# Weight transposes of a deformable convolution by halves of the array's rows, and taps on the zero border left out

**Profiler page.** The page is one execution under the profiler, slowest core; times in us unless marked ns, Lnnn a source line. Parts: engine busy times, 40 slices in busy tenths (PEclk is TensorE's granted clock), DMA queues, the critical chain, the costliest instruction groups (busy, mean ns, idle before and its releaser), DMA issues.

```text
span 309.2 us, 5008 instructions
## 1 busy us (share of the span) xinstructions
PE 273.2 (88%) x1712; PEld 239.6 (77%) x1712; DVE 206.3 (67%) x426; ACT 177.0 (57%) x334; POOL 133.6 (43%) x189
## 2 busy tenths in 40 slices
PE   2999999799999989998998989998899976999900
PEld 2768787699989889997998889997777755777700
DVE  3798666688998899759878788785253625006184
ACT  2549654688866968977789777882043006321052
POOL 8350376376666858777657966503000000000031
PEclk9999999999999999999999999999999997999985
DMA  7900966844333332333323333200000000000006
GB/s 248 330 3 3 302 202 183 271 126 136 116 114 106 113 88 77 103 107 108 108 64 106 104 103 111 83 0 2 0 0 2 0 0 0 0 2 0 2 36 243
DMA packets 25031, 28.60 MB, mean 93 GB/s; under 512 B 2461, under 2 KB 22541, under 8 KB 25000
## 3 DMA queue, kind: packets, MB, share of 16 engines
q1 hardware_dynamic: 24496, 26.98, 27.2%
q10 hardware_dynamic: 504, 1.24, 1.2%
HBM read 19.87 MB, written 6.78 MB: 86 GB/s over the span
## 4 chain that ended last, share of the span: by engine, by line
PE 71%; DVE 16%; ACT 8%; issue 2%; DMA 1%; ACTq 0%
PE PS L683 23%; PE PS L571 10%; PE PS L534 9%; PE PS L607 5%; PE PS L589 4%; PE PS L608 4%; PE PS L609 4%; PE PS L591 4%; PE PS L590 4%; DVE slo L1179 3%; DVE st L1081 2%; ACT vhi L847 2%; DVE vlo L1186 2%; ACT shi L840 2%; DVE xb L1279 2%
## 5 line engine op out<-in xcount | busy, mean ns | idle before, releaser
L453 POOL TENSOR_TENSOR vt<-rowm,hat 128x1026 f32<-128x1026 f32 x36 | 70.8, 1968 | 37.5 <-PE PS L571 36.8
L1179 DVE TENSOR_TENSOR slo<-PS,shi 114x512 fp32r<-114x512 f32 x72 | 53.6, 751 | 12.8 <-ACT shi L840 12.6
L1186 DVE TENSOR_TENSOR vlo<-PS,vhi 128x576 fp32r<-128x576 f32 (+2 forms) x84 | 50.3, 619 | 13.0 <-ACT vhi L847 13.0
L840 ACT ACTIVATE shi<-PS 114x512 fp32r<-114x512 f32 x72 | 46.3, 652 | 20.0 <-PE PS L571 19.7
L571 PE MATMUL PS<-ident,vt 128*114 128x128 f32 x324 | 47.4, 275 | 1.4 <-DVE nsm L1032 0.7
L847 ACT ACTIVATE vhi<-PS 128x576 fp32r<-128x576 f32 (+2 forms) x84 | 44.0, 546 | 7.4 <-PE PS L591 5.1
L589 PE MATMUL PS<-shi,patch 114*128 114x288 f32 x136 | 43.8, 322 | 1.9 <-DVE omh L1329 1.5
L607 PE MATMUL PS<-vhi,wdhi 128*128 128x256 f32 x144 | 43.0, 299 | 2.1 <-ACT xb L854 2.0
L683 PE MATMUL PS<-xhi,q 128*128 128x512 f32 x144 | 39.6, 422 | 4.2 <-ACT xhi L915 4.2
L473 POOL TENSOR_TENSOR xb<-xb,xs 128x512 f32<-128x512 f32 x3 | 3.7, 1274 | 87.3 <-ACT xb L920 87.3
L591 PE MATMUL PS<-shi,patch 114*128 114x288 f32 x136 | 40.8, 300 | 0.0
(11 more groups left out here) (146 smaller groups left out, 438.4 us busy)
## 6 DMA issues: line engine op xcount, KB each, us to landing
patch<-xt SPq DMA_DIRECT2D x136, 114.0 KB
xt<-xtt SPq DMA_DIRECT2D x4, 1024.0 KB, 7.1
xs<-in_x SPq DMA_DIRECT2D x3, 512.0 KB, 7.4
out<-xb SPq DMA_DIRECT2D x6, 256.0 KB, 2.3
wraw<-in_L_conv_w SPq DMA_DIRECT2D x2, 576.0 KB, 9.0
omr<-omr SPq DMA_DIRECT2D x8, 128.0 KB, 4.2
wd_raw<-in_L_conv_weight ACTq DMA_DIRECT2D x1, 576.0 KB, 6.5
xs<-in_x SPq DMA_DIRECT2D x2, 256.0 KB, 4.2
```

The source lines that it names most:

```text
L453: g.tensor_tensor(vt[:, n % 2, :, :].rearrange("p t (r j) -> p t r j", r=WR), rowm[:, n % 2, :, :].unsqueeze(3).to_broadcast([P, TAPS, WR, ...
L840: a.activation(shi[:, n % 2, lo:hi], S_PS[:, lo:hi], ACT.Copy).then_inc(shi_ok, 1)
L1179: d.tensor_tensor(slo[:, n % 2, lo:hi], S_PS[:, lo:hi], shi[:, n % 2, lo:hi], ALU.subtract).then_inc(slo_ok, 1)
L1186: last = d.tensor_tensor(places(vlo), src, places(vhi), ALU.subtract)
```

**Old kernel.**

| | before |
|---|---|
| time, median of 3 runs | 311.93 us |
| the profiled execution's own time | 310.99 us |
| its span | 309.2 us |
| TensorE matmuls busy | 273.2 us, 88% |
| TensorE weight loads busy | 239.6 us, 77% |
| VectorE busy | 206.3 us, 67% |
| ScalarE busy | 177.0 us, 57% |
| GpSimd busy | 133.6 us, 43% |
| share of TensorE in the chain that ended last | 71% |

**Reference program.**

```python
om = _conv2d(x, w_off, b_off, STRIDE, PAD)
off_y, off_x, m = jnp.split(om, 3, axis=1)
mask = jax.nn.sigmoid(m)
...
sampled = corner(y0, x0, 1 - wy1, 1 - wx1) + corner(y0, x0 + 1, 1 - wy1, wx1) + corner(y0 + 1, x0, wy1, 1 - wx1) + corner(y0 + 1, x0 + 1, wy1, wx1)
sampled = sampled * mask[:, None]
out = jnp.einsum('bckhw,ock->bohw', sampled, weight.reshape(Cout, Cin, KK)) + bias[None, :, None, None]
...
out1 = jax.nn.relu(batchnorm(conv3x3(x, q1), gamma1, beta1))
out2 = batchnorm(conv3x3(out1, q2), gamma2, beta2)
return jax.nn.relu(out1 + out2)
...
x = x + _L0_conv_ref(_gn(x), ...)
x = x + _L1_conv_ref(_gn(x), ...)
```

**Modification.** Eight of a chunk's nine transposes are made as two each, of positions 0 to 63 and 64 to 127, from the two halves of the partitions into two PSUM banks; the ninth stays whole and goes to a third bank, behind the second piece of the combination. All eight pairs now stand ahead of that piece. ScalarE and VectorE copy each bank by itself (512 elements each) and the ninth tap as a third piece (128). `shi` and `slo` are laid out by half (u), then tap, then position. In an image's last chunk only the first half and six taps are transposed. Sampling leaves out the taps that nobody reads: three in an image's first pair of rows, three in its last. The 3 x 3 convolutions begin with the middle tap (the second part ends with it) and leave out, in the six taps that touch the top or bottom zero row, that row's 32 columns.

```diff
-        S_PS = PS[0:KW, 0:3, :].rearrange("p a n -> p (a n)")
+        S_PAIR = [PS[0:KW, u, :].rearrange("p (t n) -> p t n", n=P // 2) for u in range(2)]
+        S_LAST = PS[0:KW, 2, 0:P]
...
+        def taps_at(n, u):
+            s = 4 * (n % CH) + 2 * u
+            return (K, TAPS) if s == 0 else (0, 2 * K) if s == H else (0, TAPS)
+        def by_pair(m, n):
+            return m[:, n % 2, :].rearrange("k (u t p) -> k u t p", u=2, t=TAPS)
+        def first_taps(n):
+            return min(TAPS - 1, taps_at(n, pairs(n) - 1)[1])
...
+        def tap_rows(h, k):
+            return (1 if (h, k // K) == (0, 0) else 0), H // 2 - (1 if (h, k // K) == (1, K - 1) else 0)
...
-                for k in range(TAPS):
-                    r = b % RING * ROWS + h * (H // 2) + k // K
-                    last = t.matmul(OFF_PS[(2 * b + h) % 4], woffT[:, k, :], (xhi, xlo)[part][:, r:r + H // 2, k % K:k % K + W],
-                                    start=(k == 0 and part == 0), stop=(k == TAPS - 1 and part == 1))
+                for i, k in enumerate(TAP_ORDER[part]):
+                    last = t.matmul(tap_out(OFF_PS[(2 * b + h) % 4], h, k), woffT[:, k, :], tap_in((xhi, xlo)[part], b, h, k),
+                                    start=(i == 0 and part == 0), stop=(i == TAPS - 1 and part == 1))
...
-            def turn_weights_out(n, part):
+            def turn_pairs_out(n):
                 pe.wait_ge(vt_ok, n + 1)
                 if n:
-                    pe.wait_ge(slo_ok, 2 * n - 1 + part)
+                    pe.wait_ge(slo_ok, 3 * n - 1)
                 else:
                     pe.wait_ge(xtlo_ok, B)
-                for tap in range(*PARTS[part]):
-                    last = t.transpose(S_PS[:, tap * P:(tap + 1) * P], vt[:, n % 2, tap, :], ident[:, :])
-                last.then_inc(s_mm, 1)
+                for tap in range(first_taps(n)):
+                    for u in range(pairs(n)):
+                        at = slice(u * P // 2, (u + 1) * P // 2)
+                        ins = t.transpose(S_PAIR[u][:, tap, :], vt[at, n % 2, tap, :], ident[at, at])
+                        if tap == first_taps(n) - 1:
+                            ins.then_inc(s_mm, 1 if pairs(n) == 2 else 3)
+
+            def turn_last_out(n):
+                if pairs(n) == 2:
+                    if n:
+                        pe.wait_ge(slo_ok, 3 * n)
+                    t.transpose(S_LAST, vt[:, n % 2, TAPS - 1, :], ident[:, :]).then_inc(s_mm, 1)
...
-                hi, lo = (m[:, n % 2, :].rearrange("k (t q w) -> k q t w", t=TAPS, q=4) for m in (shi, slo))
+                hi, lo = (by_pair(m, n)[:, u, :, :].rearrange("k t (q w) -> k q t w", q=2) for m in (shi, slo))
+                t0, t1 = taps_at(n, u)
...
-                    turn_weights_out(n + 2, 0)
+                    turn_pairs_out(n + 2)
                 if piece_at(n, 1):
                     combine(*piece_at(n, 1))
                 if n + 2 < CHUNKS:
                     if used:
                         pe.wait_ge(*used)
-                    turn_weights_out(n + 2, 1)
+                    turn_last_out(n + 2)
...
-            def weights_hi(n, part):
-                act.wait_ge(s_mm, 2 * n + part + 1)
+            def weights_hi(n):
+                act.wait_ge(s_mm, 3 * n + pairs(n) + (pairs(n) == 1) * 2)
                 if n >= 2:
                     act.wait_ge(v_mm, pairs_through(n - 2))
-                lo, hi = (P * tap for tap in PARTS[part])
-                a.activation(shi[:, n % 2, lo:hi], S_PS[:, lo:hi], ACT.Copy).then_inc(shi_ok, 1)
+                for u in range(pairs(n)):
+                    a.activation(by_pair(shi, n)[:, u, 0:first_taps(n), :], S_PAIR[u][:, 0:first_taps(n), :],
+                                 ACT.Copy).then_inc(shi_ok, 1 if pairs(n) == 2 else 3)
+                if pairs(n) == 2:
+                    act.wait_ge(s_mm, 3 * n + 3)
+                    a.activation(by_pair(shi, n)[:, :, TAPS - 1, :], S_LAST.rearrange("k (u p) -> k u p", u=2),
+                                 ACT.Copy).then_inc(shi_ok, 1)
```

More of the change, by code:

```diff
@@ L279, in v_parts @@
             s = 4 * (n % CH) + 2 * u
-            if s == 16:
+            if s == 0:
+                parts = ((0, 3, 9, 0), (1, 3, 9, 1))
+            elif s == 16:
                 parts = ((0, 0, 6, 16), (0, 6, 9, 0), (1, 0, 3, 17), (1, 3, 9, 1))
@@ L290, in v_parts, with tap_out, tap_in @@
                     for q, t0, t1, slot in parts]
-        PARTS = ((0, 4), (4, TAPS))
+        TAP_ORDER = [[K + 1] + [k for k in range(TAPS) if k != K + 1], [k for k in range(TAPS) if k != K + 1] + [K + 1]]
+        def tap_rows(h, k):
+            return (1 if (h, k // K) == (0, 0) else 0), H // 2 - (1 if (h, k // K) == (1, K - 1) else 0)
+        def tap_out(m, h, k):
+            r0, r1 = tap_rows(h, k)
+            return square(m)[:, r0:r1, :]
+        def tap_in(img, b, h, k):
+            r0, r1 = tap_rows(h, k)
+            r = b % RING * ROWS + h * (H // 2) + k // K
+            return img[:, r + r0:r + r1, k % K:k % K + W]
         PIECES = ((8, 7), (6, 5, 4), (3, 2), (1, 0))
@@ L451, in outer @@
                 if n >= 2:
-                    pool.wait_ge(s_mm, 2 * n - 2)
+                    pool.wait_ge(s_mm, 3 * (n - 1))
                 g.tensor_tensor(vt[:, n % 2, :, :].rearrange("p t (r j) -> p t r j", r=WR),
@@ L531, in offset_part @@
                     pe.wait_ge(off_sum, 2 * b + h - 3)
-                for k in range(TAPS):
-                    r = b % RING * ROWS + h * (H // 2) + k // K
-                    last = t.matmul(OFF_PS[(2 * b + h) % 4], woffT[:, k, :], (xhi, xlo)[part][:, r:r + H // 2, k % K:k % K + W],
-                                    start=(k == 0 and part == 0), stop=(k == TAPS - 1 and part == 1))
+                for i, k in enumerate(TAP_ORDER[part]):
+                    last = t.matmul(tap_out(OFF_PS[(2 * b + h) % 4], h, k), woffT[:, k, :], tap_in((xhi, xlo)[part], b, h, k),
+                                    start=(i == 0 and part == 0), stop=(i == TAPS - 1 and part == 1))
                     for sums, n, at in SUMS.get((b, h, part), ()):
-                        if k == at:
+                        if i == at:
                             sums(GN0, n)
@@ L577, in sample @@
                     return
-                pe.wait_ge(slo_ok, 2 * n + 2)
+                pe.wait_ge(slo_ok, 3 * n + 3)
                 pe.wait_ge(patch_in[n % PATCHES], patches_through(n))
@@ L584, in sample @@
                     pe.wait_ge(off_sum, 2 * B)
-                hi, lo = (m[:, n % 2, :].rearrange("k (t q w) -> k q t w", t=TAPS, q=4) for m in (shi, slo))
+                hi, lo = (by_pair(m, n)[:, u, :, :].rearrange("k t (q w) -> k q t w", q=2) for m in (shi, slo))
+                t0, t1 = taps_at(n, u)
                 for e in range(2):
                     m = 2 * u + e
[L588 to L591, removed]
+                    at = (slice(None), slice(None), slice(t0, t1), slice(e * HALF, (e + 1) * HALF))
+                    v = V_PS[u][:, e, :].rearrange("c (q t w) -> c q t w", q=2, t=TAPS)[:, :, t0:t1, :]
+                    t.matmul(v, patch[:, n % PATCHES, m, 0, :], hi[at], start=True, stop=False)
+                    t.matmul(v, patch[:, n % PATCHES, m, 0, :], lo[at], start=False, stop=False)
+                    last = t.matmul(v, patch[:, n % PATCHES, m, 1, :], hi[at], start=False, stop=True)
                 last.then_inc(v_mm, 1)
@@ L666, in slot @@
                 if n >= 0 and n + 1 < CHUNKS:
-                    pe.wait_ge(slo_ok, 2 * n + 4)
+                    pe.wait_ge(slo_ok, 3 * n + 6)
                     used = beside(n)
                 if n + 2 < CHUNKS:
-                    turn_weights_out(n + 2, 0)
+                    turn_pairs_out(n + 2)
                 if piece_at(n, 1):
@@ L680, in conv_part @@
                 pe.wait_ge(ready, B + b + 1 if done is c1_mm else 2 * b + h + 1 + (h == 0))
[L681 to L684, removed]
+                for i, k in enumerate(TAP_ORDER[part]):
+                    last = t.matmul(tap_out(PS[:, 2 * b + h, :], h, k), q[:, k, :], tap_in(src, b, h, k),
+                                    start=(i == 0 and part == 0), stop=(i == TAPS - 1 and part == 1))
                 if part:
@@ L726, in _ @@
                 t.matmul(O_PS, wdhi[:, 0, :], vhi[:, 0:WROWS, TAPS - 1, :], start=False, stop=True).then_inc(o_mm, 1)
-                pe.wait_ge(shi_ok, 2 * SPECULATED + 4)
+                pe.wait_ge(shi_ok, 3 * (SPECULATED + 2))
                 pe.wait_ge(vt_ok, SPECULATED + 4)
@@ L731, in _ @@
                 pe.sem_inc(v_mm, B * PAIRS - pairs_through(SPECULATED - 1))
-                pe.sem_inc(s_mm, 2 * (CHUNKS - SPECULATED - 2))
+                pe.sem_inc(s_mm, 3 * (CHUNKS - SPECULATED - 2))
                 for b in range(B):
@@ L893, in slot @@
                 if n + 2 < CHUNKS:
-                    weights_hi(n + 2, 0)
-                    weights_hi(n + 2, 1)
+                    weights_hi(n + 2)
```

(16 more changed lines are left out.)

**Effect.** Change in run time: -3.5%.

The changed kernel takes 300.83 us (median of 4 runs, 299.73 to 301.78) where the kernel before takes 311.9: 0.9651 of the time, 95% interval 0.9617 to 0.9685. It is 11.1 us faster.

The account below looks back on a forecast made before the run. The prediction took TensorE to bound the loop and counted its time alone: 2.6 us from the halves plus 2.2, 1.7 and 2 us from the taps, 8.5 in sum, 7 expected to arrive. It forecast 305 us, 298 to 315.

Parts of the forecast that it names:

- two terms: In a chunk's transposes: 80 ns for a pair of halves, and 80 ns for each of two layout changes.
- TensorE sets the end of the loop: Loop over 36 chunks: TensorE busy 152.5 of 160 us, VectorE 122, ScalarE 116; the third piece fits their idle time.
- The moving positions, not the weights, limit a whole transpose: A chunk's nine transposes: 110 ns each, set by 128 moving positions; a weight load alone would allow some 57 ns.
- The halves work together: A pair of 64 positions: 57 ns overlapped, 114 ns queued, 80 ns taken; eight pairs save 240 ns a chunk.
- 80 ns for each change of the array's layout: Two layout changes a chunk empty the pipeline; each is bounded by 165 ns and taken as 80 ns.
- the 165 ns: Bound of one layout change, from a transpose's 275 ns against its 110 ns pace.
- 80 ns saved per chunk: Transposes: what is left of 240 ns after two layout changes, in each of 32 chunks, 2.6 us.
- The taps: Unread taps in convolutions, sampling and four last chunks: the surer savings, 2.2, about 1.7 and about 2 us.
- 2.2, 1.7 and 2 us: A third of 432 convolution matmuls lose one row in 16; 48 sampling matmuls lose columns; four last chunks transpose less.
- 45 ns each: 48 sampling matmuls lose 96 of 288 columns, at most 45 ns of 135 each: about 1.7 us.
- The last chunks: Four last chunks make six half transposes instead of nine whole: about 2 us.
- I expect 7 of 8.5 to arrive: Whole sum of 8.5 us: 7 expected to arrive, since some is absorbed by waits for the other engines.

**Why the prediction was right, and where its steps were off.**

The forecast was 305 us, 298 to 315, and the kernel took 300.83: the direction and the range held, and the gain was 11.1 us where 7 were expected. Part of that is luck: two terms were mis-sized in opposite directions, and a gain that the sum did not hold came on top.

**The cause of the outcome.** Two separate savings of TensorE's time make most of it. With the unread taps left out alone, the kernel took 306.87 us, 4.9 us less than before. With the sixteen half transposes replaced by eight whole ones in the otherwise changed kernel, it took 304.94 us, so the halves bring 4.1 us. The rest, 1.9 us, lies between those two kernels, which differ in the order of the transposes and in the pieces copied.

**TensorE sets the end of the loop: right, with some slack.** In a stretch of 26 chunks in which the granted clock was 1.00, the halves took 2.8 us off TensorE's busy time and the stretch became 2.2 us shorter; putting the same halves in turn, half after half, added 5.7 us of busy time and made it 4.4 us longer. So about a fifth went into or came out of waits. The third copied piece cost nothing that can be seen: VectorE was busy for 125.3 us in the loop after, and for 128.2 us in the somewhat longer loop before.

**The moving positions, not the weights, limit a whole transpose: right.** The prediction read it from the opening, where transposes of 27 moving columns ran at twice the pace of those of 128 with the same 128 columns of weights, and put a weight load at no more than 57 ns. With the same sixteen half transposes run in turn, those of one half followed each other every 57 ns, weight load of 114 columns included, while whole ones, with the same columns of weights and twice the moving ones, need 110 ns.

**The halves work together: right, and better than assumed.** The prediction took 80 ns for a pair, between 57 if the halves overlap and 114 if their loads queue. The trace has 57 ns: the overlap is complete. That it is overlap and not the smaller size is shown by the order alone: interleaved, the two halves of a pair start 3 ns apart; in turn, each follows the one before it in its half after 57 ns, and the kernel takes 308.59 us, 7.8 us more. The Trainium skill says under "Key Properties" in "TensorEngine Tiling (Array Packing)" that different tiles can load weights and multiply in parallel. The trace agrees: 3 ns between starts in different halves, 57 ns in the same one. The two halves also write to different PSUM banks, and no run separates the two; with whole transposes a change of bank alone brought nothing (109 ns as without it).

**80 ns for each change of the array's layout: the step that failed in size.** Going into the halves' layout costs 0.14 us and coming out 0.19 us, 0.33 us together where 0.16 was taken; the way out even exceeds the 165 ns that the prediction held to be the bound of one change. A run of whole transposes already pays 0.04 us where it begins (0.92 us for eight at 110 ns). With four pairs on either side of the second piece, so that the array changes twice a chunk, TensorE was busy for 0.31 us more in each full chunk of that stretch, and the kernel took 317.32 us, slower than the one before. The Trainium skill says under "Key Properties" in "TensorEngine Tiling (Array Packing)" that changing the tiling mode drains TensorE. The trace agrees, with 0.14 and 0.19 us. This error and that of the pair partly cancel: 80 ns saved per chunk were forecast, and 0.13 us measured.

**The taps: right to a microsecond.** 2.2, 1.7 and 2 us were forecast, 5.9 in all, and 4.9 measured with whole transposes. The convolutions kept to it: a matmul of 480 columns takes 230 ns where one of 512 takes 244, about 2 us over the 144 that were shortened. The sampling matmuls did not reach their 45 ns each: 192 columns take 0.11 us, 288 take 0.135 us, so 48 of them save some 1.2 us. The last chunks gained less too: leaving out three whole transposes saves 0.33 us in each of the four, 1.3 us, and halving the other six adds nothing, as they have no partner to overlap with and still pay for the layout. From the end of the matmul before the transposes to that of the first one behind them, one such chunk takes 0.80 us with six halves and 0.78 us with six whole ones.

**"I expect 7 of 8.5 to arrive": the step that failed in its sign.** The prediction let waits for other engines take 1.5 us back. Such waits exist: of the 2.8 us that the halves saved TensorE in the stretch of 26 chunks, 0.6 did not arrive. But the new order and the pieces, which the sum put at nothing, brought more than that: with whole transposes in both, the kernel with them took 1.9 us less than the one with the taps alone, and that stretch was 2.1 us shorter (115.21 and 113.10 us) for the same matmuls. Some 1.5 us of it is that the first combining matmul behind the transposes came late less often, twice instead of 6 times in 24. By the times alone the 1.9 us are not shown, as the intervals of the two kernels overlap (0.9783 to 0.988 and 0.9715 to 0.9829), and no run separates the order from the pieces.

**What to carry to other kernels.**

Where small matmuls are limited by their moving columns, two halves of the array's rows give almost two for one, if neighbours in the instruction stream lie in different halves and, as here, write to different banks; the same instructions sorted by half gave nothing over whole ones. Gather as many of them as possible between two changes of layout: here eight pairs save 8 x (110 - 57) = 0.42 us and one change there and back costs 0.33 us, so four pairs a change lose. A matmul's columns that only multiply a zero border or feed results that nobody reads are sure savings, worth looking for first.

**What the runs showed of the hardware that was not expected.**

- A half transpose with its own weights follows another in the same half after 57 ns. The Trainium skill gives the time of a weight load as columns / 1.2 ns in "TensorE: Matmul & The Clock Gate", section "LDWEIGHTS (loading the stationary operand)", which for 114 columns is an estimate of 95 ns, and says that the row count doesn't matter. The trace agrees on the rows (133 ns for 64, 135 ns for 128) and not on the pace: a load of 114 columns every 57 ns in one half, and two every 57 ns, 3 ns apart, in alternating halves.
- Half transposes sorted by half still overlapped where the two groups meet: in 30 of 32 chunks the first three of the second half started beside the last three of the first, so sixteen took the time of 13.
- A sampling matmul of 192 columns takes 0.11 us and not 0.135 x 192 / 288 = 0.09 us. No run here separates what holds it.
- In the changed kernel's profile the granted clock was 0.54 between 57.16 and 60.66 us, near the lower of its two levels (1.2 and 2.4 GHz), while TensorE was busy all the time and sampling matmuls of 288 columns came every 0.24 us instead of every 0.135 us; from 62 to 203 us it was 1.00. TensorE had waited 1.54 us just before 55.50 us. The kernel before had the same wait and a clock of 1.00 there, so the runs don't show what makes it fall.

The windows of the changed kernel, TensorE alone:

```profile
57.16:60.66 3.50, 3.50 (x28) 0.54 0.90 259
62.00:203.00 141.00, 134.71 (x1335) 1.00 0.32 102
```
